# Two graph layers with a state-space scan: the first layer's split by groups of three tiles, in straight code

**Profiler page.** How to read it: one execution, slowest core, us unless ns; L and a number is a source line. 1 busy time by engine, 2 the same in 40 slices (tenths; PEclk the granted TensorE clock), 3 DMA queues, 4 the chain that set the end, 5 groups by cost and what they waited for, 6 DMA issues and landing times. The chain is left out here.

```text
span 3129.1 us, 38985 instructions
## 1 busy us (share of the span) xinstructions
PE 2880.8 (92%) x9873; PEld 1729.2 (55%) x9873; DVE 2807.3 (90%) x3645; ACT 1916.5 (61%) x3467; POOL 807.7 (26%) x372
## 2 busy tenths in 40 slices
PE   8999999999999999999999999999999999999742
PEld 6787777778778785444444444443444444444421
DVE  8889889888888883189999999999999999999998
ACT  6899889889889894244444454444445444444542
POOL 3200000000000001024444444344434434444444
PEclk9999999999999999999999999999999999999965
DMA  8999999999999998776666766666666666666400
GB/s 313 339 363 364 346 347 360 346 352 355 345 355 357 339 349 305 277 256 225 232 230 235 249 223 223 225 236 224 238 243 222 224 225 235 225 234 230 125 7 7
DMA packets 207531, 828.06 MB, mean 265 GB/s; under 512 B 19186, under 2 KB 79556, under 8 KB 206852
## 3 DMA queue, kind: packets, MB, share of 16 engines
q1 hardware_dynamic: 206804, 826.10, 73.9%
q0 software_dynamic: 560, 0.35, 0.1%
HBM read 816.14 MB, written 10.24 MB: 264 GB/s over the span
## 5 line engine op out<-in xcount | busy, mean ns | idle before, releaser
L1092 PE MATMUL acc<-adjb,node_h 128*128 128x512 f32 (+1 forms) x3120 | 1380.2, 590 | 0.1
L855 DVE TENSOR_TENSOR adj_lo<-adjb,adj_hi 128x512 fp32r<-128x512 f32 (+1 forms) x1560 | 964.4, 682 | 155.8 <-ACT adj_hi L592 154.3
L507 POOL TENSOR_TENSOR ysum<-ysum,weighted 128x1024 f32<-128x1024 f32 (+1 forms) x320 | 741.9, 2318 | 1159.1 <-DVE hist L920 1148.0
L1092 PEld LDWEIGHTS acc<-adjb,node_h 128*128 128x128 f32 x3120 | 600.1, 193 | 653.9 <-issue 626.2
L592 ACT ACTIVATE adj_hi<-adjb 128x512 fp32r<-128x512 f32 (+1 forms) x1560 | 872.8, 613 | 104.7 <-PE acc L1084 39.9
L920 DVE TENSOR_TENSOR_SCAN hist<-decay,state,drive 128x512 f32<-128x512 f32 (+1 forms) x640 | 788.6, 1271 | 12.0 <-issue 10.6
L1082 PE MATMUL acc<-adj_hi,item_lo 128*128 128x512 f32 (+1 forms) x1560 | 619.9, 397 | 34.9 <-DVE adj_lo L855 31.5
L650 ACT ACTIVATE decay<-dt,Aneg_c 128x512 f32<-128x512 f32 (+1 forms) x640 | 419.8, 703 | 337.1 <-DVE hist L920 333.4
L1084 PE MATMUL acc<-adj_hi,item_hi 128*128 128x512 f32 (+1 forms) x1560 | 605.5, 388 | 0.0
L1083 PE MATMUL acc<-adj_lo,item_hi 128*128 128x512 f32 (+1 forms) x1560 | 605.4, 388 | 0.0
L935 DVE TENSOR_TENSOR weighted<-hist,c_all 128x1024 f32<-128x1024 f32 (+1 forms) x320 | 378.7, 1184 | 5.7 <-PE c_all L1147 5.6
(11 more groups left out here) (125 smaller groups left out, 1683.6 us busy)
## 6 DMA issues: line engine op xcount, KB each, us to landing
adjb<-in_adj_main SPq DMA_DIRECT2D x988, 768.0 KB, 5.6
adjb<-in_adj_last SPq DMA_DIRECT2D x52, 408.0 KB, 4.2
x_in<-in_x SPq DMA_DIRECT2D x19, 256.0 KB, 7.7
x_dram<-x_s SPq DMA_DIRECT2D x19, 256.0 KB, 5.8
x_in<-x_dram SPq DMA_DIRECT2D x19, 256.0 KB, 4.5
out_rows<-x_in SPq DMA_DIRECT2D x19, 256.0 KB, 5.2
node_h<-in_featT SPq DMA_DIRECT2D x3, 1280.0 KB, 7.2
adjr<-in_adj_rest SPq DMA_DIRECT2D x38, 32.0 KB, 4.5
```

What stands on the lines that cost most here:

```text
L507: nc.gpsimd.tensor_tensor(y, y, weighted[m % 2][:, :, 0:w], ALU.add).then_inc(summed, 1)
L855: nc.vector.tensor_tensor(adj_lo[:, t % SPLIT, 0:w], adjb[:, slot, j, 0:w], adj_hi[:, t % SPLIT, 0:w].bitcast(F32), ALU.subtract).then_inc ...
L1092: ins = nc.tensor.matmul(acc[par][:, 0:w], node_h[:, cols], adjb[:, slot, j, 0:w], start=(t == 0), stop=False)
```

**Old kernel.**

| what | value |
|---|---|
| median of three runs (lowest, highest) | 3133.57 us (3131.43, 3133.70) |
| profiled execution, its own time | 3130.95 us |
| its span | 3129.1 us |
| busy: PE, DVE, ACT, POOL | 2880.8, 2807.3, 1916.5, 807.7 us |
| first and last start of the high parts (layer 0) | 16.5, 1202.8 us |
| ScalarE high part, 512 columns, and 272 columns (shortest) | 618 ns (median), 412 ns |
| VectorE `drive`, 1024 columns (mean) | 1168 ns |
| DVE busy of 400 us, 1600 to 2000 us (layer 1) | 395.95 us |
| DMA engines' mean share and rate, 260 to 320 us | 0.98, 373 GB/s |

**Task.**

```python
h = jnp.maximum(_layernorm(x), 0.0)
x = x + relu(adj @ (item_feat @ W_item.T + b_item) + h @ W_user.T + b_user)   # layer 0
h = jnp.maximum(_layernorm(x), 0.0)
# layer 1: one graph convolution, then a selective scan over the 10000 rows
h = relu(adj @ h @ gcn_w + gcn_b); h = layernorm(h) * ln_g + ln_b
x = x + mamba(h)        # conv of 4 taps, 256 channels x 16 states, gate, projection
```

**Patch.** The loops of both layers become straight code with the same chunks in the same order, so the symbolic counters (`Count`, `val`, `known`) go. In layer 0 one ScalarE and one VectorE operation now take a group of three tiles (1536 columns). High parts have 3 buffers of a group instead of 6 of a tile. Low parts have no buffers of their own: they are written over the loaded group. There are 7 load slots used in strict rotation, instead of 5 and one for the last group of a chunk, and a slot is free again once TensorE has used its group.

```diff
-RING = 5
+RING = 7
-SPLIT = 6
+SPLIT = 3
...
-        adjb = both("adjb", [P, RING + 1, GT, CW])
+        adjb_at = top["both"]
+        adjb = both("adjb", [P, RING, GT, CW])
...
-        adj_hi = place("layer0", "adj_hi", [P, SPLIT, CW], F32R)
-        adj_lo = place("layer0", "adj_lo", [P, SPLIT, CW], F32R)
+        adj_hi = place("layer0", "adj_hi", [P, SPLIT, GT, CW], F32R)
+        adj_lo = nc.alloc_sbuf_tensor_at("adj_lo", [P, RING, GT, CW], F32R, offset=adjb_at)
...
-            for c in range(3):
+            for c in range(NC):
                 one_chunk(c, c % 2)
-            with fori(0, (NC - 4) // 2) as i:
-                one_chunk(Count(i, 2, 3), 1)
-                one_chunk(Count(i, 2, 4), 0)
-            one_chunk(NC - 1, (NC - 1) % 2)
...
             def load_adj(layer, c, g, par):
...
+                slot, turn = slot_of(cc, g)
+
+                if turn >= 1:
+                    sp.wait_ge(group_used, cc * NG + g - RING + 1)
...
             def split_hi(c, g, w):
 
-                slot, turn = slot_of(g)
-                act.wait_ge(slot_in[slot], val((c * TURNS[slot] + turn + 1) * 16))
-                for j in range(GT):
-                    t = g * GT + j
-
-                    if t >= SPLIT or known(c, 1):
-                        act.wait_ge(tile_used, val(c * FULL + t - SPLIT + 1))
-                    nc.scalar.activation(adj_hi[:, t % SPLIT, 0:w], adjb[:, slot, j, 0:w], ACT.Copy
-                                         ).then_inc(adj_hi_ready, 1)
+                slot, turn = slot_of(c, g)
+                act.wait_ge(slot_in[slot], (turn + 1) * 16)
+                k = c * NG + g
+
+                if k >= SPLIT:
+                    act.wait_ge(group_used, k - SPLIT + 1)
+                nc.scalar.activation(adj_hi[:, k % SPLIT, :, 0:w], adjb[:, slot, :, 0:w], ACT.Copy
+                                     ).then_inc(adj_hi_ready, 1)
...
             def split_lo(c, g, w):
 
-                slot, _ = slot_of(g)
-                for j in range(GT):
-                    t = g * GT + j
-                    dve.wait_ge(adj_hi_ready, val(c * FULL + t + 1))
-                    nc.vector.tensor_tensor(adj_lo[:, t % SPLIT, 0:w], adjb[:, slot, j, 0:w],
-                                            adj_hi[:, t % SPLIT, 0:w].bitcast(F32), ALU.subtract
-                                            ).then_inc(adj_split, 1)
+                slot, _ = slot_of(c, g)
+                k = c * NG + g
+                dve.wait_ge(adj_hi_ready, k + 1)
+
+                nc.vector.tensor_tensor(adj_lo[:, slot, :, 0:w], adjb[:, slot, :, 0:w],
+                                        adj_hi[:, k % SPLIT, :, 0:w].bitcast(F32), ALU.subtract
+                                        ).then_inc(adj_split, 1)
...
-                        pe.wait_ge(adj_split, val(cc * FULL + t + 1))
-                        hi, lo = adj_hi[:, t % SPLIT, 0:w], adj_lo[:, t % SPLIT, 0:w]
+                        k = cc * NG + g
+                        if j == 0:
+                            pe.wait_ge(adj_split, k + 1)
+                        hi, lo = adj_hi[:, k % SPLIT, j, 0:w], adj_lo[:, slot, j, 0:w]
...
-                        ins.then_inc(tile_used, 1)
...
+                    if j == GT - 1:
+                        ins.then_inc(group_used, 1)
```

More of the change, by code:

```diff
@@ L40 @@
 FRONT_PE = ["gcn", "mean", "var", "xc0", "xc1", "z0", "z1", "dbc", "dt0", "dt1"]
[L43 to L63, removed]
 def act_at(c, name):
@@ L213, in gnn_mamba @@
         item_split = sem("item_split")
-        slot_in = [sem(f"adj_in{i}") for i in range(RING + 1)]
+        slot_in = [sem(f"adj_in{i}") for i in range(RING)]
         rest_in = sem("rest_in")
         group_used = sem("group_used")
-        tile_used = sem("tile_used")
         adj_hi_ready = sem("adj_hi_ready")
@@ L273, in width, with slot_of, rounds, chunks0 @@
         def width(c):
[L274 to L284, removed]
+            return LASTW if c == NC - 1 else CW
+        def slot_of(cc, g):
+            k = cc * NG + g
+            return k % RING, k // RING
+        def rounds(one_round):
             def at(f):
                 one_round(*[k if 0 <= k < NC else None for k in (f + 1, f, f - 1, f - 2)], f % 2)
-            for f in range(-1, 4):
+            for f in range(-1, NC + 2):
                 at(f)
[L291 to L297, removed]
-            for c in range(3):
+        def chunks0(one_chunk):
+            for c in range(NC):
                 one_chunk(c, c % 2)
-            with fori(0, (NC - 4) // 2) as i:
-                one_chunk(Count(i, 2, 3), 1)
-                one_chunk(Count(i, 2, 4), 0)
-            one_chunk(NC - 1, (NC - 1) % 2)
         item_banks = b_all + c_all
@@ L339, in load_x @@
                 settled(sp)
[L341 to L345, removed]
+                if c >= 2:
+                    sp.wait_ge(x1_ready, c - 1)
+                if c >= 1:
+                    sp.wait_ge(x_loaded, c * 16)
                 w = width(c)
                 if w == CW:
-                    sp.dma_start(x_in[par], x[bass.ds(val(c * CW), CW), :].rearrange("(r p) d -> p r d", p=P)
+                    sp.dma_start(x_in[par], x[c * CW:(c + 1) * CW, :].rearrange("(r p) d -> p r d", p=P)
                                  ).then_inc(x_loaded, 16)
@@ L358, in load_adj @@
                 cc = c + layer * NC
[L359 to L369, removed]
+                slot, turn = slot_of(cc, g)
+                if turn >= 1:
+                    sp.wait_ge(group_used, cc * NG + g - RING + 1)
                 if width(c) == CW:
-                    src = adj_main[c, g] if isinstance(c, int) else adj_main[bass.ds(val(c), 1), g].rearrange(
-                        "a p n -> (a p) n")
-                    sp.dma_start(adjb[:, slot].rearrange("p t w -> p (t w)"), src).then_inc(slot_in[slot], 16)
+                    sp.dma_start(adjb[:, slot].rearrange("p t w -> p (t w)"), adj_main[c, g]).then_inc(slot_in[slot], 16)
                 else:
@@ L379, in load_adj @@
                     w = width(c)
-                    sp.dma_start(adjr[:, par, 0:w], adj_rest[:, bass.ds(val(c * CW), w)]).then_inc(rest_in, 16)
+                    sp.dma_start(adjr[:, par, 0:w], adj_rest[:, c * CW:c * CW + w]).then_inc(rest_in, 16)
             def chunk0(c, par):
                 for g in range(NG):
-                    if not known(c, 1) and g in (1, 6, 13):
+                    if c < 1 and g in (1, 6, 13):
                         load_feat((0, 1, 6, 13).index(g))
                     load_adj(0, c, g, par)
-                    if g == 18 and known(c, 1):
+                    if g == 18 and c >= 1:
                         store_x1(c - 1)
@@ L393, in store_x1 @@
                 settled(sp)
-                sp.wait_ge(x1_ready, val(c + 1))
-                if known(c, 1):
-                    sp.wait_ge(x1_stored, val(c * 16))
+                sp.wait_ge(x1_ready, c + 1)
+                if c >= 1:
+                    sp.wait_ge(x1_stored, c * 16)
                 w = width(c)
                 if w == CW:
-                    sp.dma_start(x1_dram[bass.ds(val(c * CW), CW), :].rearrange("(r p) d -> p r d", p=P), x1_s
+                    sp.dma_start(x1_dram[c * CW:(c + 1) * CW, :].rearrange("(r p) d -> p r d", p=P), x1_s
                                  ).then_inc(x1_stored, 16)
@@ L407, in store_x1 @@
                                  ).then_inc(x1_stored, 16)
-            chunks0(sp.Fori, chunk0)
+            chunks0(chunk0)
             def load_x1(t, par):
-                if known(t, 1):
-                    sp.wait_ge(out_stored, val(t * 16))
+                if t >= 1:
+                    sp.wait_ge(out_stored, t * 16)
                 w = width(t)
                 if w == CW:
-                    sp.dma_start(x1_in, x1_dram[bass.ds(val(t * CW), CW), :].rearrange("(r p) d -> p r d", p=P)
+                    sp.dma_start(x1_in, x1_dram[t * CW:(t + 1) * CW, :].rearrange("(r p) d -> p r d", p=P)
                                  ).then_inc(x1_back, 16)
@@ L495, in add_up @@
                     return
-                pool.wait_ge(weighed, val(c * NS + (m + 1)))
+                pool.wait_ge(weighed, c * NS + (m + 1))
                 if m + 1 < NS:
-                    pool.wait_ge(scanned, val(c * NS + (m + 2)))
+                    pool.wait_ge(scanned, c * NS + (m + 2))
                 elif nxt is not None:
-                    pool.wait_ge(scanned, val(nxt * NS + 1))
+                    pool.wait_ge(scanned, nxt * NS + 1)
                 if m == 0:
-                    pool.wait_ge(front_act, val(act_at(c, "skip1")))
+                    pool.wait_ge(front_act, act_at(c, "skip1"))
                 else:
-                    pool.wait_ge(summed, val(c * NS + m))
+                    pool.wait_ge(summed, c * NS + m)
                 w = width(c)
@@ L524, in one_round @@
                         add_up(s, n - 1, None, 1 - par)
-            rounds(pool.Fori, one_round)
+            rounds(one_round)
```

(168 more changed lines are left out.)

137 lines of the change are left out of this document (68 added, 69 removed).

**Forecast.** TensorE was taken to bound the first layer, where the change acts. Stalls of +70 to +90 us less 45 us of loop time, some stalls perhaps overlapping, gave +27 us: 3160 us, range 3095 to 3195.

**After the run.** The kernel needs nearly the same time, 0.46% less.

The changed kernel takes 3118.91 us (median; 3118.57 to 3119.23), the kernel before 3133.70 us in the same comparison: a ratio of 0.9954 with a 95% interval of 0.9940 to 0.9969. It is 14.8 us faster, half a per cent and clear of the noise, where 27 us slower was forecast. The profiled span is 3116.6 us, 12.5 us shorter.

The account below looks back on a forecast made before the run.

Parts of the forecast that it names:

- Loop turns in the first layer: First layer: straight code gives back about 7 x 5 = 35 us, about 5 us for each turn of the loop.
- Stalls by the coarser hand-over: First layer: with three groups, side jobs over about 1 us stall TensorE, 3.5 to 5 us a chunk, 70 to 90 us.
- The refill: First layer, high parts: 1.5 + 1.7 us plus about 0.5 of hand-overs, 3.7 us, needed at 4.1, leaving 0.4.
- The four pieces of a normalisation: First layer, ScalarE: two normalisations in a chunk, each of four 0.48 us pieces, stall TensorE.
- Two smaller readings: First layer: a chunk of 255 matmuls takes 56.9 us; six single tiles left over 2 us of slack.
- TensorE was already kept fed, so it gains nothing: First layer: wide operations save ScalarE and VectorE time, not the bound; TensorE, at 2.04 us a group, gains nothing.
- Ten microseconds of loop turns in the second layer: Second layer: straight code gives back 10 us, since VectorE, which waited 10.6 us, is busy there nearly throughout.
- Rival of the forecast: Both layers: three groups cover side jobs, TensorE stays dense, only the loop's 45 us go: 3088 us; faster had 0.26.
- The seventh load slot: First-layer loads: one more slot moves nothing, loads being early enough.

**Why the prediction was wrong.**

The outcome in one sentence: straight code took 35.6 us of loop turns out of the first layer, the hand-over in groups of three with three buffers put 34.3 us of stalls back in, where 70 to 90 had been forecast, and what remains of the gain is 8.5 us in the first chunk and 2.9 us in the second layer. Straight code alone took 3094.31 us, the whole change 3118.91 us, the kernel before 3132 to 3134. The step that failed is the size of those stalls. Two smaller misses, 8.5 us gained that had been put at nothing and some 7 us that didn't come back in the second layer, nearly cancel by luck.

**Loop turns in the first layer, forecast 35 us: right.** The seven chunks with a turn had lasted 62.2 to 63.3 us instead of 57.37, in sum 35.6 us; in straight code without the other changes all but one last 57.36 to 57.44 us. ScalarE had idled up to 4.95 us at a turn for nothing that the profile shows. The loss has two parts that the forecast took as one. By the starts of the matmuls TensorE began its next group 3.2 to 3.5 us late, 23.5 us in seven turns; then, after this idle time, its granted clock stood at half (1.2 instead of 2.4 GHz) for 3.4 us, at the first turn for 6.8, with matmuls 0.43 instead of 0.23 us apart, and the first two groups took 1.6 us longer (2.5 at the first turn), 12.1 us in all. Behind the second turn (busy us and count of PE, PEld, DVE, ACT, POOL, then granted clock, DMA share and GB/s) it shows as

```profile
452.00:456.00 4.00, 3.49 (x10) 2.77 (x11) 4.00 (x10) 2.01 (x4) 0.00 (x0) 0.67 0.27 87
```

**Stalls by the coarser hand-over, forecast 3.5 to 5 us a chunk, 70 to 90 us over the layer: the mechanism was right, the size was not, and this turned the sign.** Measured: 59.27 against 57.37 us, 1.9 us a chunk and 34.3 us over chunks 1 to 18. With four groups of high parts (and six load slots) ScalarE's wait for TensorE fell from 153.1 to 5.4 us in 800 us and the kernel took 3095.63 us; with six slots and three groups it stayed at 3121.34. So it is the number of high-part buffers. Set against straight code with the old hand-over, group by group (medians of chunks 1 to 18), TensorE loses about 0.6 and 0.2 us behind the two pairs of table loads, and 0.7 (VectorE's row work stands beside it) and 0.4 us behind the two normalisations, 1.9 us in all. Two terms had been sized too large. The refill takes 3.6 us, not 3.7: in an undisturbed cycle of the trace ScalarE starts 0.26 us after TensorE begins the group two ahead of the one to be refilled, then come 1.49, 0.03, 1.76 and 0.06 us, which leaves 0.48 us and not 0.4. The four pieces of a normalisation overlap and take 1.64 us, not 4 x 0.48; VectorE's four pieces of row statistics overlap too, 0.87 us and not 4 x 0.28. ScalarE in the changed kernel shows it (start us, length, engine, operation, idle before):

```profile
702.28 1.49 ACT L539 ACTIVATE adj_hi<-adjb 128x1536 fp32r<-128x1536 f32 x1 [0.55 <-PE acc L1033]
703.68 1.64 ACT L516 ACTIVATE user_h<-x_in,nmr,rstd 128x128 f32<-128x128 f32 x4
705.22 2.85 ACT L539 ACTIVATE adj_hi<-adjb 128x1536 fp32r<-128x1536 f32 x2
708.40 1.49 ACT L539 ACTIVATE adj_hi<-adjb 128x1536 fp32r<-128x1536 f32 x1 [0.33 <-PE acc L1033]
```

Without a side job ScalarE idles 0.55 us before a group. The normalisation of 1.64 us makes it run two groups back to back to catch up, and by the starts of the matmuls TensorE then takes 2.44 us for a group instead of 2.04. Four single pieces of 0.48 us would have delayed it by 0.28 us more. By an estimate from these figures the two corrections make up at most 1 us a chunk (four stalls of 0.1 us and two of 0.28), and the forecast was 1.6 to 3.1 us a chunk too high. It gave no price for a single side job, so which of them took up the rest stays open.

Two smaller readings were off as well, without weight in the sum: a chunk takes 57.37 us and not 56.9, and by the counting used for the groups six single tiles had left about 1.6 us (five tiles of 0.68 less 0.62, 0.68 and 0.5), not over 2.

**"TensorE was already kept fed, so it gains nothing" from the wide operations: right from chunk 1 on, wrong for chunk 0.** There VectorE also shapes the item features and was the bound. Engines of the kernel before in the second half of chunk 0 (columns as above):

```profile
60.00:90.00 30.00, 28.67 (x144) 22.30 (x143) 30.00 (x39) 21.51 (x40) 13.12 (x8) 1.00 0.84 290
```

and of the changed kernel:

```profile
60.00:90.00 30.00, 30.00 (x154) 24.78 (x152) 26.51 (x20) 20.84 (x20) 21.33 (x18) 1.00 0.87 292
```

VectorE was busy for all 30 us; with one operation for three it is busy 26.5 and TensorE takes over as the bound. The chunk ends 8.5 us earlier, with six load slots as with seven, and in straight code alone it hardly moves (97.3 against 97.9 us). No run has the wide operations by themselves.

**Ten microseconds of loop turns in the second layer, forecast to come back whole: 2.9 us came.** The turns did go: six rounds of 91.7 to 92.8 us, 11.2 us above the others' 90.33. But a straight round takes 90.95 us, 0.62 more than a loop's round without a turn, over some 14 rounds 8.7 us. The straight rounds at the start of the kernel before, 90.95 us too, show that it is the straight code and not the new slots. The cause is an order of waits. In straight code GpSimd's running sum carries the wait for the product, and its wait for the scan, which comes last, stands on a semaphore instruction of its own ahead of it; the sum then starts 55 ns later. VectorE's operation behind the product, the scan, ends 1.08 us after the sum in the changed kernel (1697.67 to 1698.75 us), with the order of the waits changed (1699.65 to 1700.73) and in a loop's round of the kernel before (1712.05 to 1713.13), so it is held until the sum ends, and the 55 ns pass into the bound of the layer for most of the states of every round. With the wait for the scan written first the kernel took 3105.23 us, with rounds of 90.27 us.

**Rival of the forecast** (three groups cover the side jobs, TensorE stays dense, only the loop's 45 us go, 3088 us): it fell as well, since TensorE did not stay dense. Straight code with the old hand-over came close to it, at 3094.31 us.

**The seventh load slot, forecast to move nothing:** 2.3 us, in chunk 1 (61.57 us with six slots, 59.29 with seven). The medians, 3121.34 and 3118.91 us, differ by 2.4 us, but the intervals of their ratios overlap.

**What to carry to other kernels.**

Before merging small operations into a wide one, ask whether the engine that does them sets the pace, and then count the slack of the hand-over in units of the bound engine's own group: three buffers of a group leave two groups of time less the refill, 2 x 2.04 - 3.60 = 0.48 us here, and every side job longer than that plus the engine's idle time stalls the bound. Walk that through with durations that a trace shows for a whole side job (1.64 us for four pieces) and not with sums of single ones. When a change has several parts, time each alone: here straight code was worth 38 us (3132.28 to 3094.31), and the hand-over by groups lost 24.6 of it.

**What the runs showed of the hardware.**

A turn of the loop cost the first layer 5.1 us on average (35.6 us in seven turns). ScalarE stood idle for 4.7 to 4.95 us at each (33.8 us in all), TensorE began its next group 3.2 to 3.5 us late, and its granted clock then stood at half for 3.4 us (6.8 at the first turn), which cost another 1.6 us (2.5). In straight code the clock stayed at full speed through the steady part of this layer. At every one of these turns the trace has packets of 8 KB on the DMA queue that it names instruction, the first of them 1.8 to 1.9 us before ScalarE goes on; it has others between the turns, and doesn't tell for which engine they are. The Trainium skill, page Runtime: NRT & Kernel Launch, section Instruction fetch mechanics, says that a taken branch to a target outside the instruction window forces a fetch before execution goes on; the traces agree so far as the idle time stands at the turns alone and is gone in straight code, and no run here ties the packets to ScalarE.

In straight code GpSimd's sum started 0.21 us after the start of VectorE's `drive` when the wait that was satisfied last stood on a semaphore instruction ahead of the sum, and 0.16 us after it when that wait stood on the sum itself, 55 ns earlier. There the wait written first went onto the sum. The order was worth 13.7 us here (3118.91 to 3105.23).

Beside GpSimd's sum `drive` and `weighted`, which have one input in PSUM, keep 1.19 and 1.21 us. The scan, with two inputs in SBUF, is held: it ends 1.08 us after the sum, whether it started 0.34 or 0.28 us before the sum's end. The Trainium skill, page SBUF — State Buffer, section Summary: rules for kernel authors, says that an operation with two SBUF inputs and a GpSimd operation that reads SBUF exclude each other, the later one blocking until the first is done; the traces agree (1.41 us for the scan that is held, 1.25 for one that isn't).
